# One group of heads in eight: probabilities times values as one f32 product

**Profiler page.** How to read it: one execution, slowest core, us unless ns; L and a number is a source line. 1 busy time by engine, 2 the same in 40 slices (tenths; PEclk the granted TensorE clock), 3 DMA queues, 4 the chain that set the end, 5 groups by cost and what they waited for, 6 DMA issues and landing times.

```text
span 557.0 us, 10692 instructions
## 1 busy us (share of the span) xinstructions
PE 424.0 (76%) x3180; PEld 334.6 (60%) x3180; DVE 371.6 (67%) x811; ACT 289.6 (52%) x451; POOL 302.0 (54%) x239
## 2 busy tenths in 40 slices
PE   4877865889899894786966469888888888899600
PEld 2433433656666562675855358888778888878500
DVE  4877754999999999859635436566445767543742
ACT  2644264898989886422233525555555555532100
POOL 8544553999999998106777772000015553050573
PEclk9987866999999998666878869999999999999955
DMA  8555445444544431003365465554447777350342
GB/s 294 198 191 180 142 157 180 128 155 130 170 136 154 155 116 58 2 1 110 127 208 196 162 218 173 162 160 153 149 141 239 236 231 229 113 178 3 93 123 85
DMA packets 74632, 84.06 MB, mean 151 GB/s; under 512 B 7136, under 2 KB 64352, under 8 KB 74592
## 3 DMA queue, kind: packets, MB, share of 16 engines
q1 hardware_dynamic: 66992, 63.08, 35.1%
q0 software_dynamic: 6784, 19.93, 11.2%
q10 hardware_dynamic: 816, 0.52, 0.3%
HBM read 39.99 MB, written 41.68 MB: 147 GB/s over the span
## 4 chain that ended last, share of the span: by engine, by line
PE 46%; DVE 25%; issue 11%; DMA 7%; POOL 4%; SPq 3%; ACT 3%; DVEq 1%; POOLq 0%; ACTq 0%
PE psU L1468 12%; DVE mx L776 6%; PE psYB L1487 6%; POOL xn L726 4%; PE psX L1450 4%; DMA raw<-in_W 4%; PE psGT L1477 3%; PE psH L1381 3%; PE psS L1176 3%; PE psST L1257 2%; PE psG L1381 2%; DVE osum L870 2%; DVE Wex L939 1%; PE psC L1412 1%; DMA xb<-sorted_x 1%
## 5 line engine op out<-in xcount | busy, mean ns | idle before, releaser
L705 POOL TENSOR_TENSOR plo<-p,phi 128x1024 f16<-128x1024 f32 x63 | 134.0, 2146 | 32.4 <-ACT p L534 31.3
L726 POOL DMA_INDIRECT xn<-sorted_y,idx x64 | 62.0, 969 | 148.5 <-DMA sorted_y<-yb 99.6
L776 DVE TENSOR_REDUCE mx<-psS 128x4 f32<-128x512 f32 x128 | 83.4, 684 | 14.8 <-PE psS L1176 14.7
L715 POOL DMA_INDIRECT sorted_x<-xn,idx x64 | 66.6, 1040 | 42.1 <-DVE idx L1005 22.9
L532 ACT ACTIVATE phi<-psST 128x1024 f16<-128x1024 f32 x64 | 65.8, 1027 | 32.2 <-PE psST L1257 31.6
L1468 PE MATMUL psU<-Wex,xbhi 128*128 x376 | 71.1, 287 | 0.3 <-DVE xblo L1098 0.3
L534 ACT ACTIVATE p<-psST 128x1024 f32<-128x1024 f32 x64 | 65.8, 1028 | 0.0
L1176 PE MATMUL psS<-ks,qs 96*128 96x512 f32 x128 | 55.9, 482 | 12.6 <-DVE mx L776 7.9
L1468 PEld LDWEIGHTS psU<-Wex,xbhi 128*128 128x128 f32 x376 | 59.4, 195 | 0.7 <-issue 0.7
L1468 PE MATMUL psU<-Wex,xblo 128*128 x188 | 53.5, 285 | 0.0
L1257 PE MATMUL psST<-qs,ks 128*128 128x512 f32 x128 | 46.4, 445 | 7.0 <-DMA qs<-mrow 6.8
(11 more groups left out here) (201 smaller groups left out, 968.5 us busy)
## 6 DMA issues: line engine op xcount, KB each, us to landing
sorted_x<-zero SPq DMA_DIRECT2D x32, 384.0 KB, 3.2
xb<-sorted_x SPq DMA_DIRECT2D x46, 256.0 KB, 3.3
sorted_y<-yb SPq DMA_DIRECT2D x46, 256.0 KB, 2.2
q_scratch<-qhl SPq DMA_DIRECT2D x24, 256.0 KB, 2.4
qs<-q_scratch SPq DMA_DIRECT2D x32, 192.0 KB, 3.0
raw<-in_W SPq DMA_DIRECT2D x12, 384.0 KB, 3.2
raw<-in_W POOLq DMA_DIRECT2D x8, 384.0 KB, 4.0
cT<-in_ctxT SPq DMA_DIRECT2D x4, 512.0 KB, 10.7
```

What stands on the lines that cost most here:

```text
L705: pool.tensor_tensor(plo[r][:], p32[r][:], phi[r][:], ALU.subtract).then_inc(plo_made, 1)
L715: pool.indirect_dma_start(xs_dram[half], bass.IndirectOffsetOnAxis(ap=idx[:, b, k:k + 1], axis=0), xn2[:, b, :], None).then_inc(scattered[ ...
L726: pool.indirect_dma_start(gat[b % GATS][:, k * D:(k + 1) * D], None, ys_dram[half], bass.IndirectOffsetOnAxis(ap=idx[:, b, k:k + 1], axis=0))\
L776: dve.tensor_reduce(mx[slot][:, :, g // GH, g % GH], psS[g % 2][:].rearrange("p (q t) -> p q t", q=QUADS), AX, ALU.max).then_inc(max_made, 1)
```

**Timings so far.**

| what | value |
|---|---|
| median of 3 runs | 553.82 us (553.61 to 554.77) |
| profiled execution, its own time | 558.78 us |
| profiled execution, span | 557.0 us |
| granted TensorE clock, mean | 0.89 |

**Computes.**

```python
# 32 heads of 8 features; 8 groups, each with one key/value head for 4 query heads
qh = (q @ Wq.T).reshape(N, S_, HEADS, HEAD_DIM).transpose(0, 2, 1, 3)
kh = (k @ Wk.T).reshape(N, S_, GROUPS, HEAD_DIM).transpose(0, 2, 1, 3)
vh = (v @ Wv.T).reshape(N, S_, GROUPS, HEAD_DIM).transpose(0, 2, 1, 3)
kh = jnp.repeat(kh, GROUP_HEADS, axis=1)
vh = jnp.repeat(vh, GROUP_HEADS, axis=1)
score = jnp.einsum('bhqd,bhkd->bhqk', qh, kh) / math.sqrt(HEAD_DIM)
attn = jax.nn.softmax(score, axis=-1)
out = jnp.einsum('bhqk,bhkd->bhqd', attn, vh)
out = out.transpose(0, 2, 1, 3).reshape(N, S_, EMBED)
return out @ Wfc.T + bfc
# then: x = x + that; x = x + ffn(layernorm(x)), 16 experts, 4 of them per token
```

**Modification.** The second group of pair 3 (four heads, columns 512 to 1023) is no longer multiplied as f16 phi and plo by bf16 parts. Its probabilities p32 are multiplied in f32 by values V32, which hold the f32 value in the first 8 of 25 columns, zeros in the next 16 and one in the last. For this group the f16 exponential and the subtraction are left out: both are made over 512 columns of pair 3 and not over 1024. V32 is set up once: two more memsets, and one more copy in each of the four steps that cut the values.

```diff
--- before.py
+++ after.py
@@ -60,6 +60,7 @@
 QR = 2
 VW = 32
 GR = 3
+WHOLE = 3
 
 
 def build(nc, x, ctxT, WqT, WkT, WvT, WfcT, bfc, wr, W, out):
@@ -74,6 +75,10 @@
     x_t = x.rearrange("(b p) d -> p b d", p=P)
     out_t = out.rearrange("(b p) d -> p b d", p=P)
     ctx_t = ctxT.rearrange("(k p) t -> p k t", p=P)
+
+    def cut_of(p):
+
+        return GH * S if p == WHOLE else 2 * GH * S
 
     def weight_view(w):
         return w.rearrange("(k p) n -> p k n", p=P)
@@ -119,11 +124,13 @@
 
             wfc = sb("wfc", [P, KC, D], f32, att)
             V3 = sb("V3", [P, NB, GROUPS, VW], bf16, att)
+
+            V32 = sb("V32", [P, NB, VW], f32, att)
             qs = [sb(f"qs{i}", [P, QCOLS], f32r, att) for i in range(STACKS)]
             ks = [sb(f"ks{i}", [P, QUADS, HALVES, S], f32r, att) for i in range(STACKS)]
             p32 = [sb(f"p32_{i}", [P, 2 * GH * S], f32, att) for i in range(PR)]
-            phi = [sb(f"phi_{i}", [P, 2 * GH * S], f16, att) for i in range(PR)]
-            plo = [sb(f"plo_{i}", [P, 2 * GH * S], f16, att) for i in range(PR)]
+            phi = [sb(f"phi_{i}", [P, cut_of(i)], f16, att) for i in range(PR)]
+            plo = [sb(f"plo_{i}", [P, cut_of(i)], f16, att) for i in range(PR)]
             mx = [sb(f"mx{i}", [P, QUADS, HALVES, GH], f32, att) for i in range(STACKS)]
             mrow = [sb(f"mrow{i}", [HEADS, P], f32r, att) for i in range(STACKS)]
             rden = sb("rden", [P, HEADS // 2], f32, att)
@@ -529,7 +536,8 @@
                     n, r = PAIRS * b + p, p
                     act.wait_ge(st_psum, n + 1)
                     wait(act, pv_done, n - PR + 1)
-                    act.activation(phi[r][:], psST[p % 2][:], ACT.Exp, scale=SCALE).then_inc(phi_made, 1)
+                    cut = cut_of(p)
+                    act.activation(phi[r][:, 0:cut], psST[p % 2][:, 0:cut], ACT.Exp, scale=SCALE).then_inc(phi_made, 1)
                     wait(act, plo_made, n - PR + 1)
                     act.activation(p32[r][:], psST[p % 2][:], ACT.Exp, scale=SCALE).then_inc(p32_made, 1)
                     if p == 3 and exists(b - 1):
@@ -702,7 +710,7 @@
                     n, r = PAIRS * b + p, p
                     pool.wait_ge(p32_made, n + 1)
                     wait(pool, pv_done, n - PR + 1)
-                    pool.tensor_tensor(plo[r][:], p32[r][:], phi[r][:], ALU.subtract).then_inc(plo_made, 1)
+                    pool.tensor_tensor(plo[r][:, 0:cut_of(p)], p32[r][:, 0:cut_of(p)], phi[r][:, 0:cut_of(p)], ALU.subtract).then_inc(plo_made, 1)
 
             batches(pool, pool_batch)
 
@@ -788,6 +796,8 @@
 
 
             dve.memset(V3[:, :, :, 3 * HD:3 * HD + 1], 1.0)
+            steps.link(dve.memset(V32[:, :, 0:3 * HD], 0.0))
+            dve.memset(V32[:, :, 3 * HD:3 * HD + 1], 1.0)
             dve.memset(warm[:], 1.0).then_inc(warm_made, 1)
 
             def tiles(c):
@@ -812,6 +822,7 @@
                 dve.wait_ge(v_psum, c + 1)
                 vps = psV[:, 0:CT, :].rearrange("p t (g d) -> p t g d", g=GROUPS)
                 part = [V3[:, c * CT:(c + 1) * CT, :, HD * i:HD * (i + 1)] for i in range(3)]
+                dve.tensor_copy(V32[:, c * CT:(c + 1) * CT, 0:HD], vps[:, :, 2 * WHOLE + 1, :])
                 steps.link(dve.tensor_copy(part[0], vps))
                 steps.link(dve.tensor_tensor(vres[:], vps, part[0], ALU.subtract))
                 steps.link(dve.tensor_copy(part[1], vres[:]))
@@ -1045,7 +1056,8 @@
             combine(NB - 1, 0)
             dve.wait_ge(p32_made, PAIRS * NB)
             dve.wait_ge(pv_done, PAIRS * NB - PR)
-            dve.tensor_tensor(plo[PAIRS - 1][:], p32[PAIRS - 1][:], phi[PAIRS - 1][:], ALU.subtract)\
+            dve.tensor_tensor(plo[PAIRS - 1][:, 0:cut_of(PAIRS - 1)], p32[PAIRS - 1][:, 0:cut_of(PAIRS - 1)],
+                              phi[PAIRS - 1][:, 0:cut_of(PAIRS - 1)], ALU.subtract)\
                .then_inc(last_plo_made, 1)
             low_x2(0)
             dve.wait_ge(wr_in, 16)
@@ -1272,6 +1284,10 @@
                     g = 2 * p + i // GH
                     v = V3[:, bass.ds(b, 1), g, 0:3 * HD + 1].rearrange("p b d -> p (b d)")
                     to = psO[:, (p % 2) * 2 * GH + i, 0:3 * HD + 1]
+                    if i * S >= cut_of(p):
+                        ins = mm(to, p32[r][:, i * S:(i + 1) * S],
+                                 V32[:, bass.ds(b, 1), 0:3 * HD + 1].rearrange("p b d -> p (b d)"), start=True, stop=True)
+                        continue
                     mm(to, phi[r][:, i * S:(i + 1) * S], v, start=True, stop=False)
                     ins = mm(to, plo[r][:, i * S:(i + 1) * S], v, start=False, stop=True)
                 ins.then_inc(pv_done, 1)
```

**Estimate beforehand.** The prediction took a ring of TensorE and VectorE in attention to set the pace. Its terms summed to -2 to +3 us over 14 steady batches; leaning to the lower side, it forecast 552.8 us, range 547.5 to 560.

**Effect.** Run time went up by 0.8%.

The changed kernel took 559.87 us (median of 10 runs, 556.67 to 563.59) beside 555.6 us of the kernel before on the same chip: ratio 1.008, 95% interval 1.0046 to 1.0113. Two more comparisons gave 1.0048 (1.0015 to 1.008) and 1.0053 (1.0018 to 1.0088). All runs of this study together, 34 of the changed kernel and 100 of the one before (one more took 2042 us and is left out), average 559.0 and 555.9 us, a difference of 3.1 us, give or take 0.9 (two standard errors by their scatter). By fast runs alone, 34 and 88, the difference is 3.5 us. The change made the kernel slower by about half a per cent. The profiled execution took 559.89 us, with a span of 558.1 us and a mean granted clock of 0.89.

The account below looks back on a forecast made before the run.

Parts of the forecast that it names:

- likeliest case: Whole kernel: the change makes it faster, chance 0.47, against 0.22 within 0.2% and 0.31 slower.
- the sum: Attention loop: +0.4 to +0.75 us of TensorE work less 0.55 us a batch, over 14 steady batches: -2 to +3 us.
- the low end of the price of the f32 product: TensorE, ahead of the maxima's transpose: eight f32 instructions with 25 columns take only 0.6 us, 0.4 us more a batch.
- a lean to the faster side: Whole kernel: shorter exponentials and subtractions also ease the starts of later work, so the lower side; no separate size given.
- The path: Attention batches of about 8.8 us: TensorE and VectorE set the pace through maxima, transpose, row, store and next transposed scores.
- The hold: VectorE's multiplication making O waits until GpSimd's subtraction ends; halving that removes 0.66 us, about 0.55 us reaching the ring.
- The strongest way to the other side: Attention loop: VectorE's wait moves to the other multiplication or stays; the full 0.75 us a batch remain, giving 564 us.

**Why the prediction was wrong in its direction.**

The prediction was 552.8 us with a range of 547.5 to 560.0, and faster was its likeliest case. The time, 559.87 us, is inside the range at its upper edge, and the kernel was slower. The prediction was worked out from 553.82 us, the median of three runs of the kernel before; ten runs gave 555.6 us, so 1.8 us of the distance are not the change. Forecast was a change of -1 us; measured were +4.3 us by these medians and +3.1 us by all runs. Two terms of the sum failed: the low end of the price of the f32 product, and above all a lean to the faster side that no row backed.

**The main cause of the outcome.** The f32 products cost TensorE more than the shorter subtraction gives back. With the shorter exponential and subtraction alone, and all products in f16, the kernel took 554.1 and, on another chip, 555.15 us: 2.4 and 1.4 us less than the kernel before there (neither interval excludes no change). The whole change took 558.16 and 558.86 us on the same two chips, so the product added 4.1 and 3.7 us. Without the shorter work the product made the kernel 4.4% slower (580.14 us, steps of 10.81 us).

In the loop it looks like this. Eight f32 matmul instructions with 25 columns take 0.89 us where eight f16 ones took 0.20 us, and they stand ahead of the transpose of the maxima; VectorE's wait before the copy of the row grew from 0.38 to 0.86 us in every step, and 0.14 us of waiting for scores came on top. Against that, VectorE's two multiplications into O fell from 0.97 and 0.41 us to 0.29 and 0.37 us in the step that was looked at, since they meet GpSimd's subtraction hardly at all; over the whole step VectorE was busy 0.55 us less on average. More waiting of 0.62 us and less work of 0.55 us make a step of 8.91 us, not 8.85 us, in each of three traces of either kernel.

**What that explains and what it does not.** Fourteen steps of 0.06 us are about 0.9 us. All runs together say 3.1 us, give or take 0.9. The other 2 us have no place that three traces of each kernel agree on: the whole stage from the first to the last transposed scores is 0.4 us longer on average, the expert stage 1.7 us (two traces of three, with more waits for loads), the head 0.8 us, the part between attention and the experts 0.7 us shorter, and each of these moves by that much or more between executions of one of the kernels. Setting up the f32 values showed no cost in the trace: with them set up and not read, the kernel with the shorter work alone had a ratio of 0.9986 to the kernel before, and 0.9967 without. So the sign comes from the product, shown by taking it out, and part of the size stays open.

**The path** was read rightly: a ring of TensorE and VectorE through the maxima, their transpose and the row. GpSimd lost about 1 us of work in every step, and no wait of TensorE for its subtractions shows in the traces.

**The hold** was read rightly too: that a multiplication into O, always the same work, lasts longer because VectorE is held until a GpSimd subtraction under way ends. The one of 0.97 us ended with GpSimd's subtraction, and with that subtraction halved it took 0.29 us. When each of GpSimd's subtractions was made as two instructions, with no less work, the longest hold went from 2.02 to 1.11 us and the kernel with the product alone from 580.14 to 573.74 us: the hold lasts until the instruction under way ends. The Trainium skill, "SBUF — State Buffer", section "Who interferes with whom", says that a VectorE instruction with two SBUF inputs contends with a GpSimd instruction that reads SBUF, that the port pair they share is an exclusive lock, and that the order of issue decides who blocks; the traces agree (2.16 us for a multiplication that began 0.05 us behind the start of a subtraction of 2.15 us). The size of the term, 0.55 us reaching the ring, came out as well: it is what VectorE's busy time lost in a step.

**The step that failed first: the low end of the product's price.** I took 0.12 us for an instruction from an f32 product with 64 columns, and then let 25 columns make it as little as 0.6 us for eight, 0.4 us more than the f16 ones. The trace has 0.89 us for eight, 0.11 us each: from 64 to 25 columns the time hardly fell. The f16 products of the same 25 columns follow at 0.025 us. The Trainium skill, "TensorE: Matmul & The Clock Gate", section "Weight-path perf modes — Fast Weight Load (FWL) and DoubleRow", has the fast load of weights for inputs other than FP32 only; the rows fit that, as the eight f32 instructions take about as long as their weight loads (0.97 us). With 0.89 less 0.20 the added cost is 0.69 us a step, and 0.63 us by the time from the first of pair 3's products to the transpose (1.11 us, not 0.48 us). Both are in the upper part of my 0.4 to 0.75; less the 0.55 us of the hold and over 14 steps they make the kernel 1 to 2 us slower.

**The step that failed above all: the lean that had no row.** The sum was -2 to +3 us, with its middle at +0.5, and what the loop shows, +0.9 us, lies in it. I moved it down to -1 us because shorter exponentials and subtractions "ease the starts of later work", and that alone made faster the likeliest case. No row stood behind it. In the changed kernel ScalarE and GpSimd only wait longer (GpSimd 15.4 us for the exponentials in eleven steps, not 3.0 us), and VectorE waits longer too (1.07 us a step, not 0.46 us).

**The strongest way to the other side** was that the hold moves to the other multiplication. It does, if the exponential and the subtraction are shortened alone: the second multiplication rises from 0.41 to 0.85 us. The gain is then a step of 8.65 us, 0.20 us less, and one step in eleven of 10.5 us takes even that back (8.85 us on average, in both traces). In the changed kernel it did not move, because the dearer product puts that multiplication off until only 0.2 us of the subtraction are left. Its price was wrong by far as well: with the hold in place and the product in the loop I had 564 us, and the kernel with the product and the whole subtractions took 580.14 us. Holds of up to 2.0 us left TensorE gaps, and in the long step that was looked at, one of every two, the granted clock then stood at its lower level, 1.2 GHz, for about half of the time.

**What to carry to other kernels.**

Before moving work from an idle-looking engine to TensorE, find a product of the same type in the trace and take its time per instruction as the price, also where the new one has fewer columns (here 0.12 us with 64 and 0.11 us with 25). Leave out of the sum what no row backs, above all when it would choose the sign. Where VectorE and GpSimd share a loop, read how long the same VectorE instruction lasts at its shortest and at its longest; here the difference (0.29 to 2.16 us) was a wait on GpSimd's instruction, it depended on where the two met, and a shift of some tenths of a microsecond could add or take away up to a whole GpSimd instruction. Two edits then do not add up: here the product cost 24 us by itself and about 4 us on top of the shorter subtraction.

**What the hardware showed that I had not expected.**

- What went with the hold on the side of the clock: with 0.69 us more of TensorE's work in the loop and whole subtractions, the steps alternated between about 9.4 us and about 12 us. In the long step that was looked at the granted clock was 0.5 to 0.6 over 8 us, after a stretch in which TensorE was busy 2.89 of 4 us; in the short one before it the clock was full. In the changed kernel TensorE was busy 26.3 of 28 us (112 to 140 us) and kept the full clock.
- Less work gave the same average step: with the shorter exponential and subtraction alone, nine of eleven steps got shorter (8.65 us, not mostly 8.82 us), one stayed at 9.0 us and one took 10.5 us, at the same place in both traces and with a lower granted clock.
- Moving one transpose ahead of sixteen small instructions cost 45 us (603.53 us, not 558.16 us, on one chip): it put VectorE's multiplication 0.05 us behind the start of a GpSimd subtraction, and not shortly before its end.
